# Three banks for first scores, and one shared bank for value sums and turned groups, in two small-head attentions

## Chip, cores and metric

One NeuronCore of one Trainium2 chip runs the whole program: a two-layer decoder on 4 sequences of 256 tokens with 256 features, as one launch. The metric is the device time of an execution in microseconds (us), smaller is better.

## The reference

Six sublayers follow one another, each added to x. The change touches the first (self attention, 16 heads of 16 features) and the fifth (cross attention, 32 heads of 8 features, queries and keys turned by a rotary embedding). Cut to these two:

```python
x = x + _L0_attn_ref(_layernorm(x), w_qkv, b_qkv, w_out, b_out)
...
x = x + _L1_xattn_ref(_layernorm(x), ctx, pos, pos, Wq, Wkv, Wout, bout)
...

def _L0_attn_ref(...):            # NH = 16, HD = 16
    scores = jnp.einsum('bnqd,bnkd->bnqk', q, k) * SCALE
    attn = jax.nn.softmax(scores, axis=-1)
    out = jnp.einsum('bnqk,bnkd->bnqd', attn, v)
    return jnp.einsum('bsh,oh->bso', out.transpose(0, 2, 1, 3).reshape(b, s, H), w_out) + b_out

def _L1_xattn_ref(...):           # N_HEADS = 32, HEAD_DIM = 8
    q, k = apply_axial_rope(q, pos_map), apply_axial_rope(k, ctx_pos_map)
    w = jax.nn.softmax(jnp.einsum('bqhd,bkhd->bhqk', q, k) * scale, axis=-1)
    attn = jnp.einsum('bhqk,bkhd->bqhd', w, v)
    return attn.reshape(b, n, N_HEADS * HEAD_DIM) @ Wout + bout
```

## The kernel before

The kernel is written by hand, engine by engine, with semaphores; the order on each engine is the order of its program text. Six stages follow one another with a barrier between them. Both attentions are the one function small_head_attention, called with 16 heads (tiles named a_...) and with 32 heads (tiles named x_...).

**The numbers.** Queries and keys are split into bf16 parts that are stacked along the partitions (stacks, 112 rows a head for 16 features, 56 for 8), so that one bf16 matmul gives a score of nearly fp32 precision. For 8 features two heads lie in the two halves of the 128 partitions, and their matmuls can run side by side. One row of the query stack is left for the negated row maximum. A head is done in these steps, each on its engine:

- scores (TensorE, L371): four matmuls for two heads, queries on the partitions; a head fills one PSUM bank of 128 x 512.
- maxima (VectorE, L601): the negated maximum of every row, one reduction a head.
- turn_maxima (TensorE, L420), copy_maxima (ScalarE, L522) and a DMA (L301): once for 16 heads, they put the maxima into the query stack.
- shifted_scores (TensorE, L387): the scores again, now with keys on the partitions and the maximum taken off, in banks of their own. exps (ScalarE, L509) turns them into probT.
- values (TensorE, L402): for a group of four heads, each on its own 32 columns of the array, the sums of values and of ones over the keys, in two halves of 128 keys. Four calls make a half and show as eight records, since fp32 takes two passes.
- copy_group (ScalarE, L515), turn_group (TensorE, L412: two transposes to have queries on the partitions again), divide (VectorE, L608 reciprocal of the sums of ones, L610 multiply into att).

**PSUM.** It has eight banks. Before: 0 and 1 for scores, 2 and 3 for shifted scores, 4 for the sums of values, 5 for turned groups, 6 and 7 as a ring for everything else, in the order that `rounds` numbers (take_bank and emptied guard it).

**The order.** Every engine walks over half slots `at` from FIRST to LAST. A slot is one group of four heads (at // 2), its halves are p = 0 and p = 1 with two heads each. In one half slot TensorE does scores of this slot, shifted scores of the slot LAG = 5 back, half of the values of the slot 6 back, and at p = 0 turn_group of the slot 7 back; then ring work: per batch of sequences (16 half slots with 32 heads, 8 with 16) the transposes of the normalised rows (L429), the projections of q, k and v (L438), eight stacks (L451, query stacks at p = 0, key stacks at p = 1), and later the transposes of att and the output projection (out). VectorE does maxima(slot, p), at p = 0 divide of the slot 7 back, and then the ring's takes: take (L627 to L629, or L635 and L639), remainder (L643), low (L648), take_values, copy_stack (L669) and add (L676, with the row statistics L72 and L75 behind it). ScalarE does exps, at p = 1 copy_group, then its part of the ring.

The waits that matter here:

```python
if j == 0 and n + i >= 2:
    e.wait_ge(s_nm, n + i - 1)      # scores: maximum of head n-2 taken
...
e.wait_ge(s_ex, 4 * u + 4)          # values, first half
if u >= 1:
    e.wait_ge(s_gc, u)              # the group before copied from bank 4
...
e.wait_ge(s_gc, u + 1)              # turn_group
if u >= 1:
    e.wait_ge(s_no, u)              # the group before divided from bank 5
```

## Time and profile before

| | |
|---|---|
| median of 3 runs | 1521.87 us (1519.34 to 1525.49) |
| span of the profiled execution (its own time; no other is given for it) | 1524.5 us |
| stage a (16 heads), from the start | 147.5 us, TensorE busy 113.3, VectorE 88.7 |
| stage x (32 heads), 503 to 702 us | 199 us, TensorE busy 160.6, VectorE 141.5, ScalarE 112.6 |
| whole span, busy | TensorE 87%, VectorE 63%, ScalarE 52%, GpSimd 41% |

In the profile PE is TensorE's matmuls and PEld its weight loads, DVE is VectorE, ACT ScalarE, POOL GpSimd, SP SyncE. A timeline row gives the start in us from the span's start, the length of a merged run of instructions, the engine and the line, what is written and read, how many records, and in brackets the idle time of the engine before it and who ended it. Ends of matmuls are modelled, so their starts are what can be compared.

### The profile page before, as it was taken

The numbers are of one execution on the slowest core, as the hardware profiler recorded it, in microseconds if no ns is written. First come the engines' busy times: TensorE is split into PE (matmuls) and PEld (weight loads), VectorE is DVE, ScalarE is ACT, GpSimd is POOL, SyncE is SP. The second block draws the span as 40 slices with busy tenths as digits, with TensorE's granted clock in tenths as the row PEclk, the third lists the DMA queues.
The fourth block names the chain that finished last, engine by engine and source line by source line (L and its number), as shares of the span: only waits on it lengthen the run. The fifth ranks groups of instructions, "written<-read, shape, count | busy, mean of one in ns | idle before, by whom it ended". The sixth has DMA issues, their size and how long they took to land. (4 is left out here: it accounts for less than half of the span.)

```text
span 1524.5 us, 23783 instructions
## 1 busy us (share of the span) xinstructions
PE 1333.8 (87%) x8557; PEld 977.3 (64%) x8591; DVE 963.6 (63%) x1625; ACT 792.1 (52%) x1590; POOL 619.1 (41%) x556
## 2 busy tenths in 40 slices
PE   5887678798899579886789999999999879999998
PEld 4654445643487334434567777776777668888887
DVE  5773764478645687864677877777877563343433
ACT  2454114264432256663567767876887444444442
POOL 5110101101154511302556666666766445545552
PEclk8999878899999778988899999999999979999999
DMA  2000400210000100002000000000000033323231
GB/s 71 2 2 1 112 3 0 68 37 0 1 1 2 38 2 2 2 1 81 7 14 15 22 22 15 15 29 15 15 21 8 8 99 110 120 97 120 98 119 52
DMA packets 29379, 55.17 MB, mean 36 GB/s; under 512 B 6490, under 2 KB 16154, under 8 KB 29188
## 3 DMA queue, kind: packets, MB, share of 16 engines
q1 hardware_dynamic: 29284, 53.91, 11.0%
q8 instruction: 59, 0.97, 0.3%
q14 instruction: 36, 0.29, 0.1%
HBM read 52.58 MB, written 1.21 MB: 35 GB/s over the span
## 5 line engine op out<-in xcount | busy, mean ns | idle before, releaser
L2642 DVE TENSOR_TENSOR e_act<-e_gated,ps 128x512 f32<-128x512 f32 x66 | 45.4, 688 | 157.3 <-POOL e_gated L2447 154.1
L1875 POOL TENSOR_TENSOR a_raw<-a_prod 128x512 f32<-128x512 f32 x72 | 98.2, 1364 | 51.3 <-DVE a_prod L2279 51.3
L1880 POOL TENSOR_TENSOR a_q_low<-a_raw,a_q_high 128x512 fp32r<-128x512 f32 x64 | 82.7, 1293 | 86.5 <-ACT a_q_high L2139 86.5
L2276 DVE TENSOR_TENSOR a_prod<-ps,a_rot 128x512 f32<-128x512 f32 x72 | 49.7, 691 | 93.4 <-PE ps L1924 93.2
L2447 POOL TENSOR_TENSOR e_gated<-e_gate,e_wb 128x512 f32<-128x512 f32 x66 | 85.1, 1291 | 48.6 <-ACT e_gate L2568 43.9
L1884 POOL TENSOR_TENSOR a_o_low<-a_o,a_o_high 128x512 fp32r<-128x512 f32 x64 | 82.8, 1294 | 41.8 <-ACT a_o_high L2190 39.8
L2147 ACT ACTIVATE a_shift<-ident,a_nmax 128x128 bf16<-128x128 f32 x256 | 81.9, 390 | 31.7 <-DVE a_nmax L2288 31.4
L2438 POOL TENSOR_TENSOR e_we_low<-e_we,e_we_high 128x768 fp32r<-128x768 f32 x33 | 60.8, 1843 | 90.1 <-ACT e_we_high L2573 85.8
L1642 DVE SCALAR_TENSOR_TENSOR m_acc<-ps,m_conv_w,m_acc 128x1020 f32<-128x1020 f32 (+2 forms) x60 | 76.1, 1275 | 30.3 <-ACT m_acc L1562 28.9
L1396 PE MATMUL ps<-m_ln_T,m_win 128*128 128x512 f32 x192 | 88.1, 614 | 4.3 <-DMA m_win<-in_m_winT 3.5
L601 DVE TENSOR_REDUCE x_nmax<-ps 128x2 bf16<-128x512 f32 x128 | 82.6, 690 | 11.2 <-PE ps L371 10.8
L509 ACT ACTIVATE x_probT<-ps 128x512 f32<-128x512 f32 x128 | 69.3, 593 | 35.6 <-PE ps L387 34.7
L2190 ACT ACTIVATE a_o_high<-a_o 128x512 fp32r<-128x512 f32 x64 | 40.4, 631 | 89.5 <-DVE a_o L2310 88.7
L2568 ACT ACTIVATE e_gate<-ps 128x512 f32<-128x512 f32 x66 | 39.3, 598 | 91.4 <-PE ps L2501 91.3
L94 POOL TENSOR_SCALAR row_var<-row_moments 128x2 f32<-128x2 f32 x20 | 4.5, 226 | 182.6 <-DVE row_moments L75 182.6
L1924 PE MATMUL ps<-a_wo_high,a_o_high 128*128 128x256 f32 x256 | 72.7, 284 | 5.9 <-DVE res L2315 5.3
L2578 ACT ACTIVATE e_act_high<-e_act 128x512 fp32r<-128x512 f32 x66 | 41.5, 629 | 60.1 <-DVE e_act L2642 60.1
L2519 PE MATMUL ps<-e_we_high,e_act_low 128*128 128x256 f32 x256 | 72.4, 283 | 0.0
L2519 PE MATMUL ps<-e_we_low,e_act_high 128*128 128x256 f32 x256 | 72.4, 283 | 0.0
L2519 PE MATMUL ps<-e_we_high,e_act_high 128*128 128x256 f32 x256 | 72.3, 282 | 0.0
L1924 PE MATMUL ps<-a_wo_high,a_o_low 128*128 128x256 f32 x256 | 71.2, 278 | 0.0
L1924 PE MATMUL ps<-a_wo_low,a_o_high 128*128 128x256 f32 x256 | 71.0, 277 | 0.0
(440 smaller groups left out, 4246.2 us busy)
## 6 DMA issues: line engine op xcount, KB each, us to landing
e_wb<-token_weights SPq DMA_DIRECT2D x32, 512.0 KB, 3.9
e_we<-in_experts SPq DMA_DIRECT2D x33, 384.0 KB, 3.1
a_wq<-in_a_wq SPq DMA_DIRECT2D x16, 256.0 KB, 2.7
a_wo<-in_a_wo SPq DMA_DIRECT2D x16, 256.0 KB, 2.7
m_win<-in_m_winT SPq DMA_DIRECT2D x2, 1024.0 KB, 8.9
nf_pickU<-in_nf_pickU SPq DMA_DIRECT2D x1, 1152.0 KB
nf_raw<-in_ffn_w SPq DMA_DIRECT2D x3, 352.0 KB
x<-in_x SPq DMA_DIRECT2D x4, 256.0 KB, 5.5
```

Source lines behind the costliest of these rows:

```text
L509: e.activation(probT[:, n % 8, :], ps[:, T_BANK + i, :], ACT.Exp).then_inc(s_ex, 1)
L601: e.tensor_reduce(nmax[:, c % 2, :, col], ps[:, S_BANK + i, :].rearrange("p (j k) -> p j k", j=2), AX.X, ALU.max, negate=True).then_inc(s_ ...
L1396: mm = e.matmul(ps[:, 2 * (i % RING) + half, :], win[:, k, at:at + P], lnT[:, k, half * BANK:(half + 1) * BANK], start=(k == 0), stop=(k = ...
L1642: e.scalar_tensor_tensor(sums[:, :, back:S], chan[:, :, 0:S - back], conv_w[:, c, TAPS - 1 - back:TAPS - back], sums[:, :, back:S], ALU.mu ...
L1875: e.tensor_tensor(raw[:, i % 2, :], prod[:, i % 2, 0, :], prod[:, i % 2, 1, :], ALU.add).then_inc(s_raw, 1)
L1880: e.tensor_tensor(low_part, raw[:, i % 2, :], high_part.bitcast(F32), ALU.subtract).then_inc(s_xl, 1)
L1884: e.tensor_tensor(oL[:, s % OR, :], o[:, s % 2, :], oH[:, s % OR, :].bitcast(F32), ALU.subtract).then_inc(s_ol, 1)
L1924: mm = e.matmul(out, a, b, start=first and at == 0, stop=last and at == n - 1, skip_group_check=not first)
L2147: ins = e.activation(shift[:, n % 2, 2 * j + t, :], core.ident[:], ACT.Copy, scale=nmax[:, n % 2, j, t:t + 1])
L2438: e.tensor_tensor(weL[:, slot, :], we[:, slot, :], weH[:, slot, :].bitcast(F32), ALU.subtract).then_inc(s_wl, 1)
L2447: e.tensor_tensor(gated[:, half, :], gate[:, half, :], wb[:, s % SLOTS, half * BANK:(half + 1) * BANK], ALU.mult).then_inc(s_gw, 1)
L2519: mm = e.matmul(ps[:, 4 + t // 2, t % 2 * D:(t % 2 + 1) * D], a[:, s % 2, t * P:(t + 1) * P], dw(w, s % SLOTS), start=(first and t % 2 == ...
```

## The change

The scores get a ring of three banks (0, 1 and the former bank 5): head n waits for the maximum of head n - 3. The value sums and the turned group share bank 4, sums in columns 0 to 255, the turned group in 256 to 511. For that the two halves of values are issued together at p = 1, behind turn_group of p = 0, and wait until the group before is divided (s_no) in place of copied (s_gc); turn_group loses its wait for s_no. Shifted scores keep two banks, written as a ring too.

```diff
--- before.py
+++ after.py
@@ -159,7 +159,7 @@
     Q_AT = 6 if hd == 16 else 8
     V_AT = 14
     scale = float(hd) ** -0.5
-    S_BANK, T_BANK, AV_BANK, G_BANK, RING_BANK = 0, 2, 4, 5, 6
+    S_BANKS, T_BANKS, AV_BANK, RING_BANK = (0, 1, 5), (2, 3), 4, 6
     base = lambda b: 2 * UPB * (b - 1)
     shut = lambda b: 2 * (UPB * (b + 1) - 1 + LAG + 3)
     FIRST, LAST = base(0), shut(B - 1) + 2
@@ -249,6 +249,10 @@
 
         heads = lambda a: a.rearrange("p (a c) -> p a c", c=hd)
         bank = lambda r: ps[:, RING_BANK + r % 2, :]
+        NS, NTS = len(S_BANKS), len(T_BANKS)
+        score_bank = lambda n: ps[:, S_BANKS[n % NS], :]
+        shifted_bank = lambda n: ps[:, T_BANKS[n % NTS], :]
+        summed, turned = ps[:, AV_BANK, 0:S], ps[:, AV_BANK, S:2 * S]
 
         def emptied(what):
 
@@ -366,9 +370,9 @@
                 for j in range(2):
                     for i in range(2):
                         _, _, g, r, _ = where(u, 2 * p + i)
-                        if j == 0 and n + i >= 2:
-                            e.wait_ge(s_nm, n + i - 1)
-                        mm = e.matmul(ps[:, S_BANK + i, j * S:(j + 1) * S],
+                        if j == 0 and n + i >= NS:
+                            e.wait_ge(s_nm, n + i - NS + 1)
+                        mm = e.matmul(score_bank(n + i)[:, j * S:(j + 1) * S],
                                       stacks[0][r:r + KR, g, b * S + j * P:b * S + (j + 1) * P],
                                       stacks[1][r:r + KR, g, b * S:(b + 1) * S], start=True, stop=True)
                         if j == 1:
@@ -382,34 +386,31 @@
                 for k in range(2):
                     for i in range(2):
                         _, _, g, r, _ = where(u, 2 * p + i)
-                        if k == 0 and n + i >= 2:
-                            e.wait_ge(s_ex, n + i - 1)
-                        mm = e.matmul(ps[:, T_BANK + i, k * S:(k + 1) * S],
+                        if k == 0 and n + i >= NTS:
+                            e.wait_ge(s_ex, n + i - NTS + 1)
+                        mm = e.matmul(shifted_bank(n + i)[:, k * S:(k + 1) * S],
                                       stacks[1][r:r + KR, g, b * S + k * P:b * S + (k + 1) * P],
                                       stacks[0][r:r + KR, g, b * S:(b + 1) * S], start=True, stop=True)
                         if k == 1:
                             mm.then_inc(s_ts, 1)
 
-            def values(u, k):
+            def values(u):
                 b = u // UPB
-                if k == 0:
-                    e.wait_ge(s_vc, b + 1)
-                    e.wait_ge(s_ex, 4 * u + 4)
-                    if u >= 1:
-                        e.wait_ge(s_gc, u)
-                for i in range(4):
-                    h = u % UPB * 4 + i
-                    mm = e.matmul(ps[i * HV:(i + 1) * HV, AV_BANK, 0:S], v_b[:, b % 2, k, h, :],
-                                  probT[:, (4 * u + i) % 8, k * S:(k + 1) * S], start=(k == 0), stop=(k == 1))
-                if k == 1:
-                    mm.then_inc(s_av, 1)
+                e.wait_ge(s_vc, b + 1)
+                e.wait_ge(s_ex, 4 * u + 4)
+                if u >= 1:
+                    e.wait_ge(s_no, u)
+                for k in range(2):
+                    for i in range(4):
+                        h = u % UPB * 4 + i
+                        mm = e.matmul(summed[i * HV:(i + 1) * HV], v_b[:, b % 2, k, h, :],
+                                      probT[:, (4 * u + i) % 8, k * S:(k + 1) * S], start=(k == 0), stop=(k == 1))
+                mm.then_inc(s_av, 1)
 
             def turn_group(u):
                 e.wait_ge(s_gc, u + 1)
-                if u >= 1:
-                    e.wait_ge(s_no, u)
                 for j in range(2):
-                    mm = e.transpose(ps[:, G_BANK, j * P:(j + 1) * P], attG[:, u % 2, j * P:(j + 1) * P],
+                    mm = e.transpose(turned[:, j * P:(j + 1) * P], attG[:, u % 2, j * P:(j + 1) * P],
                                      core.ident[:])
                 mm.then_inc(s_gt, 1)
 
@@ -462,8 +463,8 @@
                     scores(slot, p)
                 if 0 <= slot - LAG < NU:
                     shifted_scores(slot - LAG, p)
-                if 0 <= slot - LAG - 1 < NU:
-                    values(slot - LAG - 1, p)
+                if p == 1 and 0 <= slot - LAG - 1 < NU:
+                    values(slot - LAG - 1)
                 if p == 0 and 0 <= slot - LAG - 2 < NU:
                     turn_group(slot - LAG - 2)
                 for b in range(B):
@@ -506,13 +507,13 @@
                     e.wait_ge(s_ts, n + 1)
                     if u >= 2 and p == i == 0:
                         e.wait_ge(s_av, u - 1)
-                    e.activation(probT[:, n % 8, :], ps[:, T_BANK + i, :], ACT.Exp).then_inc(s_ex, 1)
+                    e.activation(probT[:, n % 8, :], shifted_bank(n), ACT.Exp).then_inc(s_ex, 1)
 
             def copy_group(u):
                 e.wait_ge(s_av, u + 1)
                 if u >= 2:
                     e.wait_ge(s_gt, u - 1)
-                e.activation(attG[:, u % 2, :], ps[:, AV_BANK, 0:S], ACT.Copy).then_inc(s_gc, 1)
+                e.activation(attG[:, u % 2, :], summed, ACT.Copy).then_inc(s_gc, 1)
 
             def copy_maxima(c):
                 r = rounds["max", c]
@@ -598,13 +599,13 @@
                     e.wait_ge(s_sc, n + 1)
                     if c >= 2 and n % (4 * CU) == 0:
                         e.wait_ge(s_mT, c - 1)
-                    e.tensor_reduce(nmax[:, c % 2, :, col], ps[:, S_BANK + i, :].rearrange("p (j k) -> p j k", j=2),
+                    e.tensor_reduce(nmax[:, c % 2, :, col], score_bank(n).rearrange("p (j k) -> p j k", j=2),
                                     AX.X, ALU.max, negate=True).then_inc(s_nm, 1)
 
             def divide(u):
                 b, g = u // UPB, u % UPB
                 e.wait_ge(s_gt, u + 1)
-                sums = ps[:, G_BANK, 0:S].rearrange("p (j h c) -> p j h c", j=2, c=HV)
+                sums = turned.rearrange("p (j h c) -> p j h c", j=2, c=HV)
                 e.reciprocal(rsum[:, u % 2], sums[:, :, :, hd]).then_inc(s_rs, 1)
                 e.wait_ge(s_rs, u + 1)
                 e.tensor_tensor(att[:, 2 * b:2 * b + 2, g * 4 * hd:(g + 1) * 4 * hd].rearrange("p j (h c) -> p j h c", c=hd),
```

How it moves TensorE's rows. First place: stage x, half slots 28 to 30, where stacks are the only ring work (x_k_stacks,x_q_stacks on L371 or L375 is scores, x_q_stacks,x_k_stacks shifted scores, x_probT,x_v_b values, x_attG turn_group, x_parts a stack). Before:

```order
L371 MATMUL ps<-x_k_stacks,x_q_stacks 128x256 x4
L387 MATMUL ps<-x_q_stacks,x_k_stacks 128x256 x4
L402 MATMUL ps<-x_probT,x_v_b 32x256 x4
L412 MATMUL ps<-ident,x_attG 128x128 x2
L451 MATMUL ps<-x_ident,x_parts 128x128 x8
L371 MATMUL ps<-x_k_stacks,x_q_stacks 128x256 x4
L387 MATMUL ps<-x_q_stacks,x_k_stacks 128x256 x4
L402 MATMUL ps<-x_probT,x_v_b 32x256 x4
L451 MATMUL ps<-x_ident,x_parts 128x128 x8
L371 MATMUL ps<-x_k_stacks,x_q_stacks 128x256 x4
```

And changed:

```order
L375 MATMUL ps<-x_k_stacks,x_q_stacks 128x256 x4
L391 MATMUL ps<-x_q_stacks,x_k_stacks 128x256 x4
L413 MATMUL ps<-ident,x_attG 128x128 x2
L452 MATMUL ps<-x_ident,x_parts 128x128 x8
L375 MATMUL ps<-x_k_stacks,x_q_stacks 128x256 x4
L391 MATMUL ps<-x_q_stacks,x_k_stacks 128x256 x4
L406 MATMUL ps<-x_probT,x_v_b 32x256 x8
L452 MATMUL ps<-x_ident,x_parts 128x128 x8
L375 MATMUL ps<-x_k_stacks,x_q_stacks 128x256 x4
```

The four value matmuls of p = 0 (third row) have gone, and those of p = 1 are eight, between the shifted scores and the key stack; turn_group now follows the shifted scores at once. VectorE's and ScalarE's rows keep their order.

Second place: TensorE's last rows of stage x (L438 or L439 at the end is the output projection). Before:

```order
L402 MATMUL ps<-x_probT,x_v_b 32x256 x4
L412 MATMUL ps<-ident,x_attG 128x128 x2
L387 MATMUL ps<-x_q_stacks,x_k_stacks 128x256 x4
L402 MATMUL ps<-x_probT,x_v_b 32x256 x8
L412 MATMUL ps<-ident,x_attG 128x128 x2
L402 MATMUL ps<-x_probT,x_v_b 32x256 x4
L412 MATMUL ps<-ident,x_attG 128x128 x2
L429 MATMUL ps<-ident,x_ln_n 128x128 x4
L438 MATMUL ps<-x_wo,x_ln_nT 128x256 x4
```

And changed:

```order
L413 MATMUL ps<-ident,x_attG 128x128 x2
L391 MATMUL ps<-x_q_stacks,x_k_stacks 128x256 x4
L406 MATMUL ps<-x_probT,x_v_b 32x256 x8
L413 MATMUL ps<-ident,x_attG 128x128 x2
L406 MATMUL ps<-x_probT,x_v_b 32x256 x8
L413 MATMUL ps<-ident,x_attG 128x128 x2
L430 MATMUL ps<-ident,x_ln_n 128x128 x4
L439 MATMUL ps<-x_wo,x_ln_nT 128x256 x4
```

Before, the first half of the last group's sums stood ahead of the turn of the group before it; now all eight stand behind that turn, and by the wait for s_no behind its divide.

## Rows read from the trace of the kernel before

**Rows 1.** The page, sections 1 and 2: span; granted clock of TensorE in 40 slices
```profile
span 1524.5 us, 23783 instructions
...
PEclk8999878899999778988899999999999979999999
```

**Rows 2.** By stage: window, length, busy of five engines, clock, DMA share, GB/s
```profile
0.00:147.50 147.50, 113.34 (x964) 79.24 (x965) 88.74 (x179) 70.45 (x125) 35.23 (x57) 0.95 0.06 20
...
503.00:702.00 199.00, 160.57 (x1488) 82.31 (x1486) 141.51 (x290) 112.62 (x211) 43.55 (x58) 0.86 0.03 8
```

**Rows 3.** Waits, whole span: us in total, times, longest
```profile
PE ps L371 <- DVE x_nmax L601: 13.6, 26, 1.6
...
DVE x_nmax L601 <- PE ps L371: 10.8, 21, 2.0
```

**Rows 4.** Start of stage x: waits of 526:550, and one timeline row
```profile
PE ps L371 <- DVE x_nmax L601: 7.3, 12, 1.6
...
544.64 1.29 DVE L601 TENSOR_REDUCE x_nmax<-ps 128x2 bf16<-128x512 f32 x2 [0.49 <-PE ps L371]
```

**Rows 5.** Timeline, slot with stacks: start, length, engine, line [idle before <-releaser]
```profile
591.06 0.64 PE L402 MATMUL ps<-x_probT,x_v_b 128*32 128x256 f32 x8
...
592.28 0.69 DVE L669 COPY x_k_stacks<-ps 128x1024 bf16<-128x1024 bf16 x1
...
592.89 1.28 DVE L601 TENSOR_REDUCE x_nmax<-ps 128x2 bf16<-128x512 f32 x2
...
594.09 0.20 DVE L608 RECIPROCAL x_rsum<-ps 128x8 f32<-128x8 f32 x1
...
594.32 0.23 DVE L610 TENSOR_TENSOR x_ln_n<-ps,x_rsum 128x64 f32<-128x64 f32 x1
...
594.77 0.64 PE L402 MATMUL ps<-x_probT,x_v_b 128*32 128x256 f32 x8
...
595.34 0.62 PE L451 MATMUL ps<-x_ident,x_parts 128*128 128x128 bf16 x8
...
596.00 0.69 DVE L669 COPY x_k_stacks<-ps 128x1024 bf16<-128x1024 bf16 x1
```

**Rows 6.** Timeline, slot without ring work in stage x
```profile
655.01 0.64 PE L402 MATMUL ps<-x_probT,x_v_b 128*32 128x256 f32 x8
...
656.48 1.30 DVE L601 TENSOR_REDUCE x_nmax<-ps 128x2 bf16<-128x512 f32 x2 [0.38 <-PE ps L371]
...
658.37 0.64 PE L402 MATMUL ps<-x_probT,x_v_b 128*32 128x256 f32 x8
```

**Rows 7.** Timeline, slot with the query projection in stage x
```profile
606.57 0.64 PE L402 MATMUL ps<-x_probT,x_v_b 128*32 128x256 f32 x8
...
610.45 1.29 DVE L601 TENSOR_REDUCE x_nmax<-ps 128x2 bf16<-128x512 f32 x2
...
612.33 0.64 PE L402 MATMUL ps<-x_probT,x_v_b 128*32 128x256 f32 x8
```

**Rows 8.** Timeline, half slot in which maxima are turned
```profile
623.02 0.27 PE L371 MATMUL ps<-x_k_stacks,x_q_stacks 56*128 56x256 bf16 x1 [0.48 <-DVE x_nmax L601]
...
625.56 1.02 ACT L544 ACTIVATE x_q_stacks<-ps 128x1024 bf16<-128x1024 bf16 x1 [0.40 <-PE ps L451]
```

**Rows 9.** Timeline, end of stage x
```profile
694.61 0.44 PE L412 MATMUL ps<-ident,x_attG 128*128 128x128 f32 x2
...
694.97 0.64 PE L402 MATMUL ps<-x_probT,x_v_b 128*32 128x256 f32 x8
...
695.08 0.21 DVE L608 RECIPROCAL x_rsum<-ps 128x8 f32<-128x8 f32 x1 [2.46 <-PE ps L412]
```

**Rows 10.** Timeline of stage a: a new slot's scores, and its end
```profile
87.80 0.60 PE L371 MATMUL ps<-a_k_stacks,a_q_stacks 112*128 112x256 bf16 x4 [0.83 <-issue]
...
140.19 0.29 DVE L610 TENSOR_TENSOR a_ln_n<-ps,a_rsum 128x128 f32<-128x128 f32 x1
...
140.28 0.64 PE L402 MATMUL ps<-a_probT,a_v_b 128*32 128x256 f32 x8
```

## Prediction

> **What bounds the kernel now.** I read the page first, then the busy time by stage, the waits, and the order of time inside the two stages that the change touches. [rows 1]: the span is 1524.5 us (the three runs have a median of 1521.87 and reach from 1519.34 to 1525.49, so the profiled execution is at their upper end; 2.6 us are taken off at the end). [rows 2]: the edited function runs twice, in 147.5 us (16 heads, below "stage a") and in 199 us (32 heads, "stage x"). The other 1175 us are not touched. TensorE is busy 113.3 and 160.6 us there, VectorE 88.7 and 141.5: no engine is full, and what is to be won lies in waits between the two. [rows 3] sizes the wait that the edit is about: TensorE stands 13.6 us in stage x for the row maxima (L371 for L601), and VectorE stands 10.8 us there for the scores. These overlap, so 14 us is a ceiling for what a third score bank alone can give, not a sum; stage a has no such line among the waits.
>
> A slot is one group of four heads, in two half slots (p=0, p=1), each with scores of two heads, shifted scores of two heads and, before, half the sums of values. I follow time from the start of the value sums in one p=1 to the next; call that point V. [rows 5] is such a slot: V at 594.77, the next TensorE work (a stack transpose) 0.57 us later at 595.34. In this slot TensorE does not wait for VectorE. In [rows 6] there is no ring work: V at 655.01 and 658.37, 3.36 us apart, and VectorE stood 0.38 us for scores.
>
> **Part 1: third score bank.** Head n waits for maximum n-3 instead of n-2. No instruction is added. The scores of p=1 no longer need the second maximum of p=0, only the first, 0.69 us earlier. It pays where VectorE starves because scores are late. At the start of stage x TensorE's wait is long, 7.3 us, but VectorE's gap before the first turned maxima only 0.49 us [rows 4]; the rest there is VectorE's own work. I take **-0.5 us**, bounds 0 and -1.
>
> **Part 2: one bank for sums and turned groups.** Before, value sums waited for the group copy (s_gc), long done. Now all eight value matmuls stand at p=1 and wait for divide of the group before (s_no). Divide is queued on VectorE behind both maxima of p=0 and needs turn_group of the same p=0. What is queued behind the waiting value sums on TensorE: the ring work of p=1 and the scores and shifted scores of the next slot, so VectorE's and ScalarE's next work too. From the start of the maxima of p=0 to V this is 1.30 (two reductions [rows 6]) + 0.23 (reciprocal) + 0.23 (multiply) [rows 5] + about 0.1 = 1.87 us. Before, V waited for the same maxima by another way: second score, shifted scores, switch, some 0.5 us after them. So V comes at nearly the same time.
>
> **Part 3: eight matmul calls in one place.** p=0 loses 0.57 us of TensorE work, p=1 gains it, less one entry and exit. Half the sums takes 0.57 to the next work, and a second half in a row should add 0.48 (estimate: 0.57 less about 0.09 for the switch; bounds 0.40 and 0.57), so V to the next work becomes 1.05. The Trainium skill (TensorEngine Tiling (Array Packing), Key Properties) says that changing the tiling mode drains TensorE, which speaks for a gain here; by the rule alone all 48 slots would gain that 0.09 us and the sum would be -4 us.
>
> So per slot: where TensorE's own work sets the pace, -0.1. Where the path V, ring work of p=1, VectorE's work on it, maxima of p=0, divide, V sets it, +0.4 to +0.5, since the time won at p=0 is only waited away.
> - Stack at both halves, nothing else: V 1.05 + stack until VectorE's copy 0.66 (595.34 to 596.00) + copy until the maxima 0.61 (its 0.69 overlaps; 592.28 before 592.89) + 1.87 = 4.19. Before: 594.77 less the V before it (591.06) = 3.71 [rows 5]. **+0.4**, three such slots in stage x (one of them +0.1): +0.9.
> - Query or output projection at p=1: 606.57 to 612.33 is 5.76 before [rows 7]. Now 1.05 + 3.31 (607.14, where the projection starts 0.57 after V, to the maxima at 610.45) + 1.87 = 6.23. **+0.5** each, five in stage x: +2.5.
> - Slots with nothing at p=1 or pure VectorE work: 1.05 + 0.38 + 1.87 = 3.30 against 3.36; with heavy TensorE work at p=0, -0.1. Seven count: -0.7.
> - Where the maxima are turned, the shift rows come by DMA and the shifted scores one slot on wait for them. [rows 8]: the stack copy on ScalarE starts at 625.56, 0.40 us after ScalarE had become free, for want of TensorE's transpose, which came behind 0.57 us of value sums and a wait of 0.48 us for a maximum. Both go: the DMA starts 0.85 us earlier, with the switch 0.95. Twice: -1.9.
> - End of stage x: [rows 9] before, turned at 694.61, last half of the sums at 694.97. Now turn, 0.47 to the reciprocal, 0.23 + 0.23 + 0.1 for divide, then 1.05 of sums; the half before the turn is saved, but the copy that turn needs comes 0.25 later: +0.7 for divide, +0.48, -0.57, +0.25 = **+0.85**. The drain of five slots before it is set by exps and gains nothing; p=1 there grows by 0.1: +0.5.
>
> Stage x: -0.5 + 0.9 + 2.5 - 0.7 - 1.9 + 1.35 = **+1.65 us**.
>
> Stage a: the matmuls of 112 rows don't run in pairs and nearly every half has a stack. [rows 10]: TensorE is idle before the scores of a new slot (0.83 us, for the key copy that follows the maxima of p=1), while p=0 is all its own work. Fourteen slots lose the switch, 0.1 each: -1.4. The third bank finds almost no wait. The output projection moves the last maxima's DMA by +0.4 and the drain adds 0.2. At the end add and the statistics stand before divide on VectorE: divide ended at 140.48 while the sums ran from 140.28 [rows 10]; now the sums wait, from about 141.1: +0.8, and the same tail as in x: +0.85. Stage a: **+0.9 us**.
>
> Sum +2.5 us on 1524.5: 1527.0 for an execution like the profiled one, **1524.4 us** against the median of 1521.87. Part 1 is worth less than its wait since VectorE, once fed, has its own 2 x 1.30 + 0.46 = 3.1 us a slot to do. No queue's DMA and nothing of GpSimd's is moved past anything.
>
> **Rivals.** A measurement of this kernel can tell about 0.5%, 7.6 us, from no change.
> 1. *The wait for maxima goes and stays gone* (faster). If divide comes in time, the 13.6 us of [rows 3] go but for the 7.3 at the start of x where VectorE is full, and 48 slots save 0.1 for the switch: -6.3 - 4.8 = -11, 1511 us. For it: in [rows 5] VectorE had ended both maxima 0.6 us before V. Against: divide needs 0.5 of them. Chance 0.15.
> 2. *Divide in every slot* (slower, other side of faster). If the PE-bound slots aren't, because the banks let VectorE fall back further, all 48 slots pay 0.48 less what the DMA chains hide, and the tails come on top: 40 x 0.4 less 1.9 + 2.6 = +17, about 1538. It decides from the point where divide ends later than TensorE's own work before V; at 594.77 in [rows 5] the two lie within 0.1 us (computed divide 594.65). Against: slots with projections at p=0 have over 1 us to spare. Chance 0.15.
> 3. *The clock* (slower). [rows 2] show 0.95 and 0.86 granted on average of the levels 2.4 and 1.2 GHz, and [rows 1] have the digits 7, 7, 8 in the slices from 495 us on, where stage x starts with TensorE waiting. TensorE would now stand for longer at p=0 and work longer at p=1. If stage x's 0.86 fell to 0.80, 199 x 0.06 = 12 us of full-speed work would take twice as long at worst: +12, 1534. The Trainium skill (TensorE: Matmul & The Clock Gate, A second HAM failure mode) warns that cycling through PSUM banks with short idles makes the clock swing. That rule speaks against this change; in [rows 6] waits of such length pass at full clock, so it gets 0.08.
> 4. *The change does nothing for the order*: heads are still issued in pairs, first halves of both, then second halves, so head by head holds for the waits alone. The result then is parts 2 and 3, +3 us: inside the forecast.
>
> **Numbers.** Forecast (with rival 4) 0.62, rival 1 0.15, rivals 2 and 3 0.23. The range stops just short of rival 1 and of rival 2's 1538, and takes in rival 3: 1512 to 1535; the forecast's own range is 1518 to 1530. Faster by over 0.5%: 0.15; within: 0.62; slower: 0.23.
>
> **What would show it.** Right: TensorE's wait for x_nmax at L375 falls from 13.6 to under 8, a new wait of the value matmuls (L406) for the multiply of divide appears with 5 to 15 us, V to the next work about 1.05 us, slots with a stack at p=1 4.2 us apart, those without 3.3, and the end of each stage 0.8 to 1.7 us longer from its last scores. Wrong: no wait on the multiply at L406 (rival 1), or all slots of x over 4 us (rival 2), or more low clock in stage x with the waits as before (rival 3).

## Result, and the profile after

| | before | after | ratio |
|---|---|---|---|
| first comparison, us | 1522.55 (1518.17 to 1531.06) | 1516.13 (1508.07 to 1524.92) | 0.9957 [0.9941, 0.9972] |
| second comparison (experiment 5) | 1528.32 (1519.82 to 1534.96) | 1517.49 (1512.43 to 1528.67) | 0.9937 [0.9912, 0.9962] |
| profiled span, two executions each | 1524.5, 1520.1 | 1515.2, 1523.4 | |

The change makes the kernel faster by about half a per cent: 6.4 us by the medians of the first comparison. Forecast was +2.5 us. The two profiled executions of the changed kernel lie 8.2 us apart, so the spans alone decide nothing; what follows compares stages and slots, which repeat far better.

The page of the kernel after (against [rows 1]) and the busy time of stage a (against [rows 2]; columns as there). Then stage x alone, from its first scores to the end of its output projection, before and after:
```profile
span 1515.2 us, 23771 instructions
...
PEclk8999878899999779987899999999999979999999
```
```profile
0.00:147.50 147.50, 110.59 (x966) 82.16 (x967) 87.66 (x179) 70.09 (x125) 34.64 (x57) 0.94 0.06 20
...
526.78:700.54 173.76, 147.68 (x1406) 72.54 (x1404) 124.13 (x253) 104.07 (x201) 27.11 (x39) 0.88 0.01 2
...
524.19:693.44 169.25, 141.15 (x1406) 75.05 (x1404) 122.19 (x253) 104.15 (x201) 27.15 (x39) 0.90 0.01 2
```
Stage x does the same 1406 records of TensorE with 141.15 us busy where it had 147.68, at a granted clock of 0.90 for 0.88. A matmul at half clock counts as busy for longer, so part of this is the clock; how much of the time is, has to be worked out slot by slot.

The waits, whole span (against [rows 3]: 13.6 and 10.8):
```profile
PE ps L375 <- DVE x_nmax L602: 11.2, 15, 1.5
DVE x_nmax L602 <- PE ps L375: 8.1, 15, 2.0
PE ps L406 <- DVE x_ln_n L611: 4.4, 12, 0.7
PE ps L406 <- DVE a_ln_n L611: 1.3, 3, 0.7
```
TensorE's wait for the maxima fell by 2.4 us only, and the wait for divide, 5.7 us, is new.

The slot with stacks (against [rows 5]), timeline:
```profile
583.79 1.07 PE L406 MATMUL ps<-x_probT,x_v_b 128*32 128x256 f32 x16
...
584.80 0.62 PE L452 MATMUL ps<-x_ident,x_parts 128*128 128x128 bf16 x8
...
585.45 0.69 DVE L670 COPY x_k_stacks<-ps 128x1024 bf16<-128x1024 bf16 x1 [0.69 <-PE ps L452]
...
586.06 1.29 DVE L602 TENSOR_REDUCE x_nmax<-ps 128x2 bf16<-128x512 f32 x2
...
587.26 0.20 DVE L609 RECIPROCAL x_rsum<-ps 128x8 f32<-128x8 f32 x1
587.49 0.23 DVE L611 TENSOR_TENSOR x_ln_n<-ps,x_rsum 128x64 f32<-128x64 f32 x1
...
587.86 0.64 PE L406 MATMUL ps<-x_probT,x_v_b 128*32 128x256 f32 x8 [0.34 <-DVE x_ln_n L611]
```
V is the start of the value sums of p=1, as in the prediction. The order of the steps is the predicted one: V to the next work 1.01 us (584.80 less 583.79; forecast 1.05), copy at 585.45, maxima at 586.06, divide, and V released by divide 4.07 us after the V before (forecast 4.19, before 3.71). Two other kinds of slot, one without ring work and one with the query projection:
```profile
650.12 0.42 PE L406 MATMUL ps<-x_probT,x_v_b 128*32 128x256 f32 x4
...
653.36 0.42 PE L406 MATMUL ps<-x_probT,x_v_b 128*32 128x256 f32 x4
```
```profile
599.80 1.07 PE L406 MATMUL ps<-x_probT,x_v_b 128*32 128x256 f32 x16 [0.45 <-DVE x_ln_n L611]
...
605.91 0.42 PE L406 MATMUL ps<-x_probT,x_v_b 128*32 128x256 f32 x4 [0.21 <-DVE x_ln_n L611]
```
3.24 and 6.11 us: forecast 3.30 and 6.23, before 3.36 and 5.76 [rows 6, 7]. These slots come near the forecast, and still the stage is shorter. The stages (start of a stage to the end of its output projection, from the times of their first and last instructions):

| us | before, twice | after, twice |
|---|---|---|
| stage a, from the start of the span | 149.41, 149.87 | 148.37, 149.61 |
| stage x, from its first scores | 173.75, 173.80 | 169.24, 169.39 |
| all the rest, untouched | 1201.4, 1196.5 | 1197.6, 1204.4 |

Stage x is 4.45 us shorter and repeats within 0.15 us; stage a 0.65 shorter. Together -5.1 us, inside the interval of the first comparison (-9.0 to -4.3 us). The rest scatters by 8 us with no sign that follows the change.

**Where stage x gained.** Stage x has 32 V and 31 spacings from one V to the next; they are numbered 1 to 31 below. First they are parted by whether either kernel has TensorE at the low level (1.2 GHz) in the slot or in the 1 us before it:

| stage x | us, after less before |
|---|---|
| first scores to first V (29.00 to 27.74) | -1.26 |
| 16 slots at full clock in both | +0.93 |
| 15 slots with low clock in either | -4.59 |
| last V to end (5.56 to 5.98) | +0.42 |

The slots at full clock in both went the forecast's way. But this parts the gain by place, not by cause. The output projection stands in spacing 26 (4.38 to 5.22, in the first group), and its neighbour, which gives time back, in the second; so do the slots in which the maxima are turned. How much of the -4.59 is the clock's is worked out in the section on the prediction. Between first and last V the clock is low for 23.9 us before and 17.1 after. Two of the falls before, as windows (columns as in [rows 2]; each first row is the stretch before the fall, the second the fall):
```profile
584.20:587.40 3.20, 1.70 (x24) 0.89 (x24) 3.05 (x5) 1.83 (x5) 0.00 (x0) 1.00 0.01 3
587.40:590.80 3.40, 3.40 (x28) 1.86 (x28) 0.43 (x2) 1.55 (x3) 0.00 (x0) 0.50 0.00 0
611.30:614.70 3.40, 1.92 (x20) 0.73 (x21) 3.37 (x9) 1.88 (x4) 1.84 (x3) 1.00 0.01 2
614.70:618.20 3.50, 3.50 (x29) 1.36 (x33) 2.68 (x6) 2.23 (x4) 2.71 (x5) 0.51 0.00 0
```
and one of after:
```profile
567.80:571.20 3.40, 2.01 (x21) 0.91 (x24) 3.37 (x8) 2.45 (x6) 2.76 (x4) 1.00 0.00 0
571.20:574.60 3.40, 3.40 (x27) 1.40 (x28) 3.40 (x6) 2.24 (x6) 2.51 (x4) 0.50 0.00 0
```
Read the clock column (1.00, then 0.50) and the first busy figure: before each fall TensorE was busy 1.7 to 2.0 us of 3.2 to 3.4, behind it, all of the time. The two slots of before in which these falls stand, spacings 7 and 12, are 6.88 and 5.77 us long; the same slots after have full clock and 4.96 and 4.72. Not all of that is the clock. The first one has a twin, the same slot one batch (eight slots) on, with full clock also before: 5.38 us. So 1.50 us of the 1.92 go with the clock and 0.42 with the order. The second is followed by a short one, 3.80, and the pair is 9.57 before and 9.02 after: the clock has at most 0.55 of it.

### The profile page after: what moved, and what is told of

Its sections match the earlier page's. It is cut to its first block and busy times, and to the rows that moved or that the text cites. A ratio compares the mean times of both kernels' runs of the same rounds, so it can differ in the third digit from the quotient of the medians.

```text
span 1515.2 us, 23771 instructions
## 1 busy us (share of the span) xinstructions
PE 1322.7 (87%) x8591; PEld 982.0 (65%) x8591; DVE 957.4 (63%) x1625; ACT 791.7 (52%) x1590; POOL 619.5 (41%) x556
## 5 line engine op out<-in xcount | busy, mean ns | idle before, releaser
L2439 POOL TENSOR_TENSOR e_we_low<-e_we,e_we_high 128x768 fp32r<-128x768 f32 x33 | 60.8, 1844 | 89.7 <-ACT e_we_high L2574 85.3
L2569 ACT ACTIVATE e_gate<-ps 128x512 f32<-128x512 f32 x66 | 39.3, 597 | 93.2 <-PE ps L2502 93.1
```

## The experiments

In the tables "slot a" is a slot of stage a with stacks at both halves; "stack", "projection" and "light" are the three kinds of stage x read above; all are V to V, in us, from one profile each. The columns of whole stages hold whatever low clock fell into them: stage a up to its first V alone took 58.6 to 61.4 us in these profiles, with 10.2 to 17.1 us at the low level. Experiments 1 to 4 shared one series of the kernel before, 5 to 8 another, 9 to 11 a third.

**1. Two score banks.** The change with the third bank taken away again.
```
-    S_BANKS, T_BANKS, AV_BANK, RING_BANK = (0, 1, 5), (2, 3), 4, 6
+    S_BANKS, T_BANKS, AV_BANK, RING_BANK = (0, 1), (2, 3), 4, 6
```


> The changed kernel with its score ring cut from three banks to two; sums and turned groups still share bank 4 and all value sums stand at p=1. Theory S (the switch): the gain of the change is that TensorE enters and leaves the four-column form of the value sums once a slot instead of twice, 0.26 us a slot in stage a and 0.14 in stage x, 16 and 32 slots, some 8 us; the third bank adds at most 2. Then this one stays at 1515 to 1519 us, ratio 0.995 to 0.998. Theory B (the bank): the gain is the third score bank, and moving the value sums alone is a loss. Then this one is at or above the kernel before, 1522 to 1527 us, and TensorE's wait for x_nmax is back at 13 us or more.

**2. Merged sums only.** The kernel before with all eight value calls at p=1; two score banks, sums and turned groups in banks of their own, so without the wait for divide.
```
...
-                if 0 <= slot - LAG - 1 < NU:
-                    values(slot - LAG - 1, p)
+                if p == 1 and 0 <= slot - LAG - 1 < NU:
+                    values(slot - LAG - 1)
```


> The kernel before with one edit: all eight value matmul calls at p=1. Banks, score ring of two and the wait for the group copy stay, so no wait for divide. Theory S: nearly the whole gain and none of the divide chain's price, 1512 to 1516 us; from the start of the value sums to the next TensorE work 1.00 us instead of 0.57, and VectorE-chained slots no longer +0.35. Theory B: no gain, 1520 to 1525 us, since the maxima wait is untouched.

**3. Halves apart, both at p=1.** The kernel before, with both halves at p=1 but the shifted scores between them.
```
+                if p == 1 and 0 <= slot - LAG - 1 < NU:
+                    values(slot - LAG - 1, 0)
                 if 0 <= slot - LAG < NU:
                     shifted_scores(slot - LAG, p)
-                if 0 <= slot - LAG - 1 < NU:
-                    values(slot - LAG - 1, p)
+                if p == 1 and 0 <= slot - LAG - 1 < NU:
+                    values(slot - LAG - 1, 1)
```


> As the one before it, but the two halves of the value sums stand on either side of the shifted scores of p=1: same engine order between half slots, same banks, but two entries into the value form a slot again. Theory S: the gain of merging is gone, 6 to 9 us slower than e2, so 1520 to 1525 us. Theory P (the gain comes from taking TensorE work out of p=0, where it delayed turn_group, the stacks and the turned maxima): within 2 us of e2.

**4. Value sums last.** The change with the value sums moved behind the ring work of p=1.
```
-                if p == 1 and 0 <= slot - LAG - 1 < NU:
-                    values(slot - LAG - 1)
...
                 if at % (2 * CU) == 0 and 0 < at <= 2 * NU:
                     turn_maxima(at // (2 * CU) - 1)
+                if p == 1 and 0 <= slot - LAG - 1 < NU:
+                    values(slot - LAG - 1)
```


> The changed kernel with the value sums at the end of the half slot p=1, behind its ring work. The prediction's chain (value sums, ring work of p=1, VectorE's work on it, maxima, divide, next value sums) is cut: the stack or projection of p=1 is done while TensorE would wait for divide. If that chain holds the changed kernel in slots with ring work at p=1 (+0.35 us each in five slots with a projection and two with stacks of stage x), this one is 2 to 5 us faster than the changed kernel, 1511 to 1514 us, and the projection slots of stage x fall from 6.1 to 5.2 us. If the chain is not what holds those slots, within 1 us of the changed kernel.

| | ratio to before | slot a | stack | projection | light | stage a | stage x |
|---|---|---|---|---|---|---|---|
| before | 1 | 5.28 | 3.71, twin 3.91 | 5.75 | 3.36 | 149.41 | 173.75 |
| after | 0.9957 [0.9941, 0.9972] | 5.02 | 4.07 | 6.10 | 3.24 | 148.37 | 169.24 |
| 1 two banks | 0.9967 [0.9945, 0.9988] | 5.23 | 4.15 | 6.18 | 3.36 | 149.41 | 171.03 |
| 2 merged only | 0.9988 [0.9962, 1.0015] | 5.23 | 4.15 | 6.18 | 3.36 | 146.88 | 170.30 |
| 3 halves apart | 1.0009 [0.9988, 1.0030] | 5.47 | 4.39 | 6.43 | 3.56 | 149.10 | 176.49 |
| 4 sums last | 0.9896 [0.9875, 0.9917] | 4.00 | 3.66 | 5.26 | 3.24 | 139.11 | 166.86 |

What follows. *The expectations.* None of the theories held as it stood. Experiment 1 came out at the ratio of theory S, but with the wait of theory B, 19.6 us. Experiment 2 missed the 1512 to 1516 us of theory S: median 1524.8, where theory B had 1520 to 1525, and its stack and projection slots stay long without any wait for divide. Experiment 3 was 0.9 us slower than 2 by the medians, with overlapping intervals, but 6.2 us longer in stage x. Experiment 4 came out just below its 1511 to 1514 us, and most of its gain on the change is in stage a, which the expectation did not name: 6.5 us between first and last V.

*Merging* (before to 2): +0.43 in projection slots; +0.24 in stack slots, against the twin, since the slot of 3.71 begins right where a stretch of low clock ends (V at 591.06, the fall shown above ends at 590.8) and is 0.20 us shorter than the same slot one batch on, 3.91, which has full clock; nothing in light ones. Slots a gain 0.05, but five of the other slots of stage a gain 0.28 or 0.29 each (7.01 to 6.72, for one). *A second entry into the form of the value sums and out of it* (2 to 3) costs 0.24 us in a slot, 0.20 in a light one. Experiment 3 also puts half of the sums ahead of the shifted scores, and at each entry the type changes with the form, from bf16 to fp32; these are not told apart. The kernel before pays that second entry too, at p=0. *The wait for divide* (2 to 1) costs nothing in the steady slots; it shows in the ends, where two slots of stage a are 5.29 and 2.72 us instead of 4.93 and 1.94. *The third bank* (1 to after) takes 0.21 off a slot a, 0.08 off stack and projection slots, 0.12 off light ones, and 1.27 us off the start of stage x (29.01 to 27.74). The waits of experiment 1 show its place:
```profile
PE ps L375 <- DVE x_nmax L602: 19.6, 46, 1.6
DVE x_nmax L602 <- PE ps L375: 10.0, 19, 2.1
```
Merging alone *raises* TensorE's wait for the maxima from 13.6 [rows 3] to 19.6 (19.7 in experiment 2); the third bank then takes 8.4 of it away and 4.4 come back in stage x as the wait for divide. The third bank with the halves left at p=0 and p=1 wasn't tried: turn_group would write into the bank of the sums while their accumulation is still open.

Experiment 4 is the fastest form here with the change's banks. A slot of stage a, TensorE's timeline with one row of VectorE, after:
```profile
106.16 1.07 PE L406 MATMUL ps<-a_probT,a_v_b 128*32 128x256 f32 x16
107.16 0.65 PE L452 MATMUL ps<-a_ident,a_parts 128*112 128x128 bf16 x8
...
107.86 0.69 DVE L670 COPY a_k_stacks<-ps 112x1024 bf16<-112x1024 bf16 x1 [0.77 <-PE ps L452]
...
108.65 0.60 PE L375 MATMUL ps<-a_k_stacks,a_q_stacks 112*128 112x256 bf16 x4 [0.83 <-issue]
```
and experiment 4:
```profile
100.87 1.07 PE L406 MATMUL ps<-a_probT,a_v_b 128*32 128x256 f32 x16
102.04 0.60 PE L375 MATMUL ps<-a_k_stacks,a_q_stacks 112*128 112x256 bf16 x4
...
103.57 0.60 PE L375 MATMUL ps<-a_k_stacks,a_q_stacks 112*128 112x256 bf16 x4
104.01 0.63 PE L391 MATMUL ps<-a_q_stacks,a_k_stacks 112*128 112x256 bf16 x4
104.48 0.61 PE L452 MATMUL ps<-a_ident,a_parts 128*112 128x128 bf16 x8
105.02 0.64 PE L406 MATMUL ps<-a_probT,a_v_b 128*32 128x256 f32 x8
```
After, the stack waits behind the sums, and TensorE is idle for 0.83 us before the next scores. The row names no releaser; the copy of the key stack ends at 108.55, 0.1 us before them. In experiment 4 the stack goes first and the sums fill that gap: the next scores follow with no idle time. V to V falls from 5.02 to 4.00 and 4.15.

**5. The change again.** No edit.

> The changed kernel once more, as the yardstick of this group (first comparison: ratio 0.9957, span 1515.2). Both theories expect a ratio of 0.994 to 0.998, slots of stage a without a projection 5.02 us, light slots of stage x 3.24 us, stack slots of stage x 4.07 us, because these do not depend on the clock drawn by the untouched stages.

Measured 0.9937 [0.9912, 0.9962], just below what was expected; the slots are 5.02, 3.24 and 4.07 (4.06), as expected. Stage x has its low clock at the same distances from the first V in both profiles of after (+19.3, +63.7, +121.7 us), and in that of experiment 8, where stage x is the same.

**6. Sums last, two banks.** Experiment 4 with the edit of experiment 1.

> Value sums last in p=1, but two score banks only (0, 1). Theory B (the third bank is worth 0.1 to 0.2 us a slot whatever else is done): slots of stage a are 4.2 to 4.5 us, TensorE's wait for x_nmax rises from 9.9 to 20 us, the ratio is 0.993 to 0.996. Theory P (the chain over the value sums to the maxima was the limit, and once it is cut the third bank finds nothing left to win): ratio 0.989 to 0.991, slots of stage a 4.0 to 4.35 us as with three banks.

**7. Sums last, no wait for divide.** Experiment 2 with the move of experiment 4.

> Value sums last in p=1, two score banks, and sums and turned groups in banks of their own, so that the value sums wait for the group copy and not for divide. Against e6_last_two_banks this takes away the divide wait alone. If the divide wait costs only at the ends of a stage, as e2_merged_only against e1_two_banks showed, both are the same in the steady slots and 1 to 2 us apart per stage end: ratio 0.001 to 0.003 lower than e6. If the divide wait now stands in every slot of e6, 10 us or more apart (48 slots by 0.2 us).

**8. Sums last in stage a only.** `hd == 16` in front of the moved call, `hd != 16` in front of a second one at the old place.

> Three score banks; the value sums are last in p=1 in stage a alone, and where the change has them in stage x. Theory P with the per-slot numbers of e4_values_last: stage a falls from 148.4 to 139 us and stage x stays at 169: ratio 0.990 to 0.992, nearly all of what e4 brought. If e4's gain was the clock of other stretches (its untouched stretches were 3 us shorter) the ratio is 0.994 to 0.996.

| | ratio to before | slot a | stage a | stage x | last slot of a, of x |
|---|---|---|---|---|---|
| 6 last, two banks | 0.9916 [0.9885, 0.9946] | 4.21 | 141.51 | 166.04 | 2.73, 2.67 |
| 7 last, no divide wait | 0.9888 [0.9859, 0.9917] | 4.21 | 142.62 | 163.97 | 1.94, 1.94 |
| 8 last in a only | 0.9920 [0.9892, 0.9949] | 4.00 | 139.56 | 169.25 | 2.73, 2.67 |

With the sums last the third bank is still worth 0.21 in a slot a, so the bank does not go idle once the chain is cut; but first to last V of stage a is 74.51 with it and 74.58 without, since other slots give it back, and the ratios of 4 and 6 overlap. TensorE's wait for x_nmax is 14.8 us in experiment 6, between the two expectations; neither theory stands alone. The wait for divide costs 0.7 to 0.8 us at each stage end, less than the 1 to 2 us expected, and nothing between, and the ratio of 7 lies 0.003 below 6, as expected, though within the intervals. Experiment 8 has stage a of 4 and stage x of after, to 0.5 us, and its ratio is at the upper edge of what was expected.

**9. The kernel before, profiled again.** No edit.

> The kernel before, profiled a second time. Theory C (the low clock in stage x is set by the order of work there and so repeats): the stretches of low clock stand at the same distances from the first value sums as in the first profile (+18.0, +31.6, +58.9, +93.1 and +123.8 us), and the spacings of the value sums agree within 0.1 us, 6.88 and 5.77 us among them. Theory N (the low clock is chance): other places, and these two spacings fall to about 5.0 and 4.7 us.

```profile
583.10:586.30 3.20, 1.71 (x24) 0.89 (x24) 3.07 (x5) 1.85 (x5) 0.00 (x0) 1.00 0.01 3
586.30:589.70 3.40, 3.40 (x28) 1.85 (x30) 0.43 (x2) 1.50 (x3) 0.00 (x0) 0.50 0.00 0
610.20:613.60 3.40, 1.92 (x21) 0.69 (x20) 3.37 (x9) 1.88 (x4) 1.84 (x3) 1.00 0.01 2
613.60:617.00 3.40, 3.40 (x25) 1.37 (x25) 2.52 (x6) 2.24 (x4) 2.54 (x5) 0.50 0.00 0
```
These are the two falls shown above for before, 1.1 us earlier since the whole stage starts 1.1 us earlier. From the first V they stand at +18.0, +31.6, +58.9 and +93.1 in both profiles; only the last differs (+127.2 for +123.8, and one more at +110.1), and with it spacings 23 to 28, by up to 0.8 us each. The spacings 6.88 and 5.77 came back as 6.88 and 5.83, first to last V as 139.23 for 139.19. That is theory C but for the last fall: most of the low clock belongs to the order of work in this stage. In stage a one fall did not repeat: the slot that was 10.02 us is 8.51 here, so one stretch of 3.4 us at the low level cost 1.51 us.

**10 and 11. Needless work in an idle gap, and elsewhere.** Experiment 1 with four transposes of the identity into the free bank 5, for batches 2 and 3 of stage x; in 10 behind the turn of the norms, in 11 behind the value projection.
```
+            def fill():
+                for j in range(4):
+                    e.transpose(ps[:, 5, j * P:(j + 1) * P], core.ident[:], core.ident[:])
...
                         turn(b, "norm", (s_n, 2 * b + 2))
+                        if hd == 8 and b >= 2:
+                            fill()
```


> e1_two_banks (two score banks, merged sums) with four transposes of the identity into the free bank 5, behind the turn of the norms of batches 2 and 3 in stage x, 0.44 us of needless TensorE work each. In e1 TensorE was busy 2.19 of the 3.4 us before the low clock of 599.7 us, with 0.57 us idle right where the four go. Theory C (a stretch with much idle time on TensorE brings the low clock behind it, and that costs 1.7 us here): the low clock at +48.8 us after the first value sums goes, the slot of the query projection falls from 7.83 to 6.1 us, and stage x ends 1 to 1.7 us earlier than e1's 171.0 in spite of more work. Theory N: stage x is as long as in e1 or 0.3 to 0.9 us longer, the low clock where it was.

> The same eight needless transposes, but behind the value projections of batches 2 and 3 in stage x, where TensorE has no idle time and is followed by 3.4 us at full load. Control for e11: both theories expect the low clock at +48.8 us to stay, the slot at 7.8 us, and stage x 0 to 0.9 us longer than e1's 171.0. If it shortens stage x as well, the four transposes help by another way than the idle time that they fill.

Experiment 1, then 10, then 11, two stretches at the same distance from the first V:
```profile
596.30:599.70 3.40, 2.19 (x24) 1.26 (x24) 3.35 (x10) 2.07 (x5) 0.00 (x0) 1.00 0.00 0
599.70:603.10 3.40, 3.40 (x20) 1.95 (x17) 0.96 (x2) 1.35 (x3) 0.00 (x0) 0.50 0.03 10
```
```profile
602.70:606.10 3.40, 2.94 (x31) 2.00 (x28) 3.11 (x8) 1.95 (x4) 0.00 (x0) 1.00 0.00 0
606.10:609.50 3.40, 3.08 (x31) 2.04 (x31) 1.96 (x5) 1.47 (x3) 0.00 (x0) 1.00 0.05 10
```
```profile
603.75:607.15 3.40, 2.19 (x24) 1.27 (x20) 3.31 (x11) 1.95 (x4) 0.00 (x0) 1.00 0.00 0
607.15:610.55 3.40, 3.40 (x32) 1.97 (x28) 1.45 (x3) 1.47 (x3) 0.00 (x0) 1.00 0.04 10
```
And a stretch of experiment 1 in which TensorE is busy for less still, with no fall behind it:
```profile
638.50:641.90 3.40, 1.68 (x19) 0.81 (x17) 3.33 (x10) 1.33 (x3) 1.61 (x5) 1.00 0.00 1
641.90:645.30 3.40, 2.98 (x38) 1.45 (x36) 2.97 (x7) 2.55 (x5) 0.46 (x1) 1.00 0.03 6
```
| | ratio to before | projection slot | first to last V, stage x | stage x |
|---|---|---|---|---|
| 1 | 0.9967 [0.9945, 0.9988] | 7.83 | 136.04 | 171.03 |
| 10 | 0.9985 [0.9968, 1.0003] | 6.18 | 134.51 | 172.30 |
| 11 | 0.9976 [0.9956, 0.9997] | 6.18 | 136.64 | 173.21 |

In 10 the fall goes and the slot drops by 1.65 us with 0.44 us of work added, as theory C expected. But the whole stage was 1.3 us longer, not shorter: it came in at the low clock for longer (first scores to first V 30.65 for 29.01, before any of the added work), and went out of it at the low clock too. And the control missed: in 11 the same stretch is as idle as in 1, 2.19 us busy, and no fall follows; instead falls come at +59.0, +89.7 and +123.8. So a stretch in which TensorE idles is not enough for a fall; where the falls stand changed with each of these two small changes, and first to last V by -1.5 and +0.6 us. That filling idle time *as such* keeps the clock up is not shown.

## Why the prediction was wrong

The forecast was a loss of 2.5 us, and the kernel is about 6.4 us faster. The step that failed most is part 1, the price of the third bank; the second is what merging gains in slots that ring work of p=1 doesn't hold. To see either, the clock has to be taken out first.

**Stage x at one clock.** The low level also stood in the slots of the kernel before, of experiment 1 and of after, in different places. An estimate of each with every slot at full clock:

| first to last V of stage x, us | before | 1, two banks | after |
|---|---|---|---|
| as profiled | 139.19 | 136.04 | 135.51 |
| time at the low level in it | 23.9 | 6.8 | 17.1 |
| every slot at full clock, estimate | 133.8 to 134.9 | 133.5 | 131.2 |
| the rest, cost of the low clock | 4.3 to 5.4 | 2.6 | 4.3 |

For the third row a slot with low clock is replaced by the same slot of another profile of the same order where that has full clock there (9 for before; 2, 10 and 11 for experiment 1, where all 31 are found), else by its twin eight slots away (6.88 by 5.38), and in the drain by the 2.93 us of experiment 1. Two pairs of before, spacings 4 and 5 and 12 and 13, have full clock nowhere; they lie between 9.02 (experiment 1) and 9.57 us (as profiled with one stretch), hence the range. A check without any replacing: spacings 12 to 16 hold exactly one stretch of 3.4 us in all three kernels, and are 23.17, 22.91 and 22.55 us; with the stretch in the same place as before, +59.0, experiment 11 has 22.38.

So from before to after the order of work gives -2.6 to -3.7 us between first and last V, and the clock 0 to -1.1. With the start (-1.26) and the end (+0.42) the order alone makes stage x 3.4 to 4.5 us shorter, where +1.65 was forecast. In experiment 1 it is the other way round: of its -3.15 us between first and last V, 1.7 to 2.8 are the clock's.

By the prediction's own steps:

- **Part 1, the third bank, failed.** "-0.5 us, bounds 0 and -1", and for stage a "almost no wait". Measured from experiment 1 to after: -1.27 at the start of stage x, about -2.2 in its slots at full clock, and -0.64 in stage a, where neither has low clock between first and last V: about -4.1 us. The times of whole executions don't show it, 0.9967 and 0.9957 overlap: by the table above the low clock takes 1.7 us of it back in stage x, and the untouched stages scatter by more. The start shows how it was mis-sized. VectorE's waits for scores there, before and after (windows 526:556 and 524:552):
```profile
DVE x_nmax L601 <- PE ps L371: 4.0, 5, 2.0
...
DVE x_nmax L602 <- PE ps L375: 2.8, 2, 2.0
```
  The prediction took the one of 0.49 us [rows 4] and called the rest VectorE's own work. Three went, 0.38, 0.49 and 0.38 us, and the start became 1.27 us shorter. No value sums run there (29.00 us before, 29.01 in experiment 1), so merging has no part in it. In the slots, half of the 2.2 lies in two in which the maxima are turned (spacing 6, 3.85 to 3.29, and by this twin spacing 14), the rest is 0.08 in stack and projection slots and 0.12 in light ones. Merging does lengthen the wait that the bank then shortens (13.6 to 19.6); whether the bank would be worth less without it is not shown.
- **What merging gains was too small.** In slots with heavy TensorE work at p=0 (spacings 1, 9 and 17) it gives -0.15 to -0.30 each, in spacings 23 to 25, with nothing at p=1, -0.10 to -0.28: together -1.3, where -0.7 was forecast for seven slots of these kinds. The five slots of the drain stay at 2.93 us, where +0.5 was forecast. The turned maxima gain 0.9 twice by merging alone (spacings 14 and 15: 4.31 and 5.38 before, 3.85 and 4.93 in experiments 10 and 11), as forecast (0.95). In sum parts 2 and 3 come to 0.0 to -1.1 us in stage x, with the ends, where +2.15 was forecast.
- **The losses came about as forecast, with two readings by luck.** V to the next work 1.01 (forecast 1.05). Projection slots +0.35 (+0.5), of which merging +0.43. The stack slot that was read is +0.36 (+0.4), but its row of 3.71 stands right behind a stretch of low clock; against the twin, 3.91, it is +0.16. Light slots are -0.12 (-0.1), but not by the switch: merging leaves them at 3.36 (experiments 1 and 2), and the bank takes the 0.12. The ends: stage a +0.79 and +0.28 in its last two V spacings that divide holds, stage x +0.42 behind the last V.
- **The chain of part 2 has the right length, but divide is not what it costs.** The new wait for divide is there, 5.7 us, at the lower edge of "5 to 15". Yet experiment 2 has no such wait and the same 4.15 and 6.18 us as experiment 1. What makes these slots longer is that all the sums stand ahead of the ring work of p=1; experiment 4, with the sums behind it, has 3.66 and 5.26.
- **The sum took every slot at the clock of its row, and rival 3 gave the clock one sign only.** [rows 2] had 0.86 for the stage; where in the stage the clock was low, and what those slots would be without it, was not looked up. That spoiled the row of 3.71 us, but by the table above the clock did not turn the sign of the whole.

The rivals: 1 (the wait for maxima goes) has the sign, and 11.2 of 13.6 us of its wait stayed. 2 fell, light slots shorten. 3 had the clock falling further in stage x; it rose, and moved the stage by 1.1 us at most. The Trainium skill's warning about a swinging clock under short idles (TensorE: Matmul & The Clock Gate, A second HAM failure mode) fits the falls shown here, each behind a stretch in which TensorE was busy 1.7 to 2.2 us of 3.2 to 3.4; it did not tell the direction, and experiments 1 and 11 have such stretches with no fall.

Stage a: between first and last V, experiment 9 and the first profile of after have no low clock, 82.37 and 81.03 us: -1.34, of which -0.71 comes with merging and the wait for divide (experiment 1) and -0.64 with the bank. The 0.5 us behind the last V (7.09 to 7.57) goes the other way. Forecast was +0.9. Open: whether the untouched stages have a part in the 6.4 and 10.8 us of the medians (5.1 are shown), and what makes a fall.

## What to carry to other kernels

To price an extra bank, add up every gap of the engine that reads it, over all kinds of slot, and not one row: here one gap of 0.49 us stood for three that went at the start alone, and most of the bank's worth lay elsewhere. Before pricing a slot by its row, look whether the clock was low in it or just before it, and take its twin one batch on where that one has full clock; stretches of low clock, each worth up to 1.7 us, move with the order of the work. When two kernels are compared, first put their slots at one clock: slots "with low clock" hold changes of the order as well. And ask what stands behind the work that is merged: with the sums behind the stack instead of ahead of it, they fill the 0.83 us for which TensorE stood idle before the next scores, and the kernel is 1.0% faster than before instead of 0.4%.

## What was not expected of the hardware

- The low clock is no noise in stage x: its stretches stood within 0.1 us of the same distance from the first value sums in three executions with after's order, and the first four did so in both of before's, though the stage started some 9 us apart (first V at 547.84 and 556.97).
- The same work at the two levels: 3.4 us at 1.2 GHz cost 1.51 us (10.02 and 8.51, before), 1.56 (9.78 and 8.22, after), 1.65 (7.83 and 6.18, experiments 1 and 10); in light slots of stage x about 1.0 (4.39 against 3.36). Elsewhere it cost almost nothing: spacings 12 and 13 are 9.02 at full clock and 9.08 and 9.45 with such a stretch (experiments 1, 10 and 11; for full clock their twins), and spacing 5 of after is 4.38 with a whole stretch in it where its twin is 4.30.
- A stretch in which TensorE is little busy is neither enough for a fall nor does its depth decide. Experiment 1 fell behind 2.19 us busy of 3.40 and did not fall behind 1.68 of 3.40; experiment 11 did not fall behind the same 2.19.
- Leaving the value sums' form of matmul (128 rows by 32 columns, fp32) for bf16 scores and coming back to it costs 0.24 us, in experiment 3 against 2. The Trainium skill (TensorEngine Tiling (Array Packing), Key Properties) says that the engine drains at such a change; by that rule, the trace agrees.
